# A decoder layer on eight cores: the last wait travels on the instruction on VectorE, ScalarE and GpSimd

**Profiler page.** The page is one execution under the profiler, slowest core; times in us unless marked ns, Lnnn a source line. Parts: engine busy times, 40 slices in busy tenths (PEclk is TensorE's granted clock), DMA queues, the critical chain, the costliest instruction groups (busy, mean ns, idle before and its releaser), DMA issues.

```text
span 474.1 us, 17071 instructions; the slowest of 8 cores (468.7 to 474.1 us)
## 1 busy us (share of the span) xinstructions
PE 406.8 (86%) x5856; PEld 297.6 (63%) x5856; DVE 360.7 (76%) x965; ACT 296.2 (62%) x597; POOL 142.7 (30%) x259
## 2 busy tenths in 40 slices
PE   6579898898899967797999999999999999886993
PEld 6447566565677855565667766776677666654451
DVE  4479898889974332568999998989999989897380
ACT  3468778688796556446666766676667666652122
POOL 2022322323311331112255325532543254224301
PEclk9899999999999998799999999999999999999796
DMA  7941141231222110000010011001100100000000
GB/s 163 321 150 22 14 68 15 60 54 27 30 53 25 35 40 9 24 22 3 24 37 16 22 36 35 20 20 35 35 17 22 36 13 12 4 12 12 1 11 24
DMA packets 42615, 18.72 MB, mean 39 GB/s; under 512 B 34082, under 2 KB 40482, under 8 KB 42404
## 3 DMA queue, kind: packets, MB, share of 16 engines
q1 hardware_dynamic: 42532, 17.64, 15.2%
HBM read 13.44 MB, written 4.19 MB: 37 GB/s over the span
## 4 chain that ended last, share of the span: by engine, by line
PE 45%; DVE 27%; issue 14%; ACT 8%; DMA 2%; DVEq 1%; POOL 1%; SPq 1%; ACTq 0%; POOLq 0%
DVE mx L1042 10%; PE scores L502 9%; PE work L301 6%; PE work L354 3%; ACT e L655 3%; PE work L517 3%; PE scores L330 3%; PE scores L373 3%; PE work L360 2%; PE work L492 2%; DMA wself<-w_self 2%; PE work L307 2%; PE work L291 2%; PE work L405 2%; DVE q L1018 2%
## 5 line engine op out<-in xcount | busy, mean ns | idle before, releaser
L1042 DVE TENSOR_REDUCE mx<-scores 128x8 bf16<-128x1024 f32 x64 | 76.4, 1218 | 2.6 <-PE scores L320 2.2
L502 PE MATMUL scores<-wgu,xqt 128*128 128x352 f16 x384 | 67.2, 313 | 0.0
L655 ACT ACTIVATE e<-scores 128x1024 f32<-128x1024 f32 x64 | 62.4, 1034 | 6.2 <-PE scores L337 5.9
L934 POOL TENSOR_TENSOR var_f<-mv_f,eps 128x1 f32<-128x1 f32 x16 | 6.7, 418 | 131.7 <-DVE mv_f L1140 131.7
L502 PEld LDWEIGHTS scores<-wgu,xqt 128*128 128x128 f16 x384 | 35.8, 98 | 15.9
L681 ACT ACTIVATE scores<-bias_kq 128x1024 f32<-128x1024 f32 x32 | 32.8, 1025 | 14.2 <-DVE mx L1042 14.1
L354 PE MATMUL work<-e,v 128*32 128x128 f32 x1024 | 36.7, 284 | 1.5 <-ACT e L655 0.8
L517 PE MATMUL work<-wdn,hqt 128*128 128x256 f16 x288 | 37.4, 277 | 0.0
L780 ACT ACTIVATE q<-work,qk_scale 128x256 f16<-128x256 f32 x64 | 28.5, 471 | 13.6 <-PE work L492 8.1
L768 ACT ACTIVATE hqt<-work 128x384 f16<-128x384 f32 x64 | 27.9, 487 | 12.7 <-PE work L523 9.5
L901 POOL TENSOR_TENSOR wnorm<-wnorm,wmagic 128x384 f32<-128x384 f32 x12 | 11.9, 996 | 69.4 <-DVE wnorm L1113 69.4
(11 more groups left out here) (166 smaller groups left out, 1016.9 us busy)
## 6 DMA issues: line engine op xcount, KB each, us to landing
wraw<-w_ffn SPq DMA_DIRECT2D x3, 768.0 KB, 14.8
x_o<-x SPq DMA_DIRECT2D x16, 128.0 KB, 2.2
ctx_dram<-ctx SPq DMA_DIRECT2D x16, 128.0 KB, 3.3
wraw<-ctxt SPq DMA_DIRECT2D x4, 512.0 KB, 5.5
att<-ctx_dram SPq DMA_DIRECT2D x16, 128.0 KB, 2.2
out<-y_sb SPq DMA_DIRECT2D x16, 128.0 KB, 1.7
xt_a<-xt SPq DMA_DIRECT2D x3, 512.0 KB, 16.3
wcross<-w_cross SPq DMA_DIRECT2D x1, 1024.0 KB, 18.4
```

Of the source, the lines that this page charges most:

```text
L502: ins = pe.matmul(scores[:, 2 * half + kind, 0:HALF], xqt16[:, x_part, c, :], wgu[:, w_part, c, at:at + HALF], start=(n + c == 0), stop=(x ...
L655: act.activation(t.e[:, 2 * pair:2 * pair + 2, :, :].rearrange("p g h n -> p (g h n)"), scores[:, 2 * pair:2 * pair + 2, :].rearrange("p g ...
L1042: dve.tensor_reduce(at[:, 2 * pair:2 * pair + 2, :, 0], scores[:, 2 * pair:2 * pair + 2, :].rearrange("p g (h k) -> p g h k", k=P), AX_X, ...
```

**Starting point.**

| measure | before |
|---|---|
| median of 3 runs | 475.44 us (475.0 to 475.56) |
| profiled execution | 475.68 us, span of the slowest core 474.1 us |
| TensorE matmul busy | 406.8 us (86%) |
| VectorE busy | 360.7 us (76%), 965 instructions |
| ScalarE busy | 296.2 us (62%), 597 instructions |
| GpSimd busy | 142.7 us (30%), 259 instructions |
| chain that ended last | TensorE 45%, VectorE 27%, issue 14%, ScalarE 8% |
| instructions in all | 17071 |

**Task.**

```python
def attn(x):      # self: scores + sigmoid(et_gate) * time_bias[clip(pos)] + is_gate
    Q, K, V = (heads(x @ W.T + b) for W, b in ((Wq, bq), (Wk, bk), (Wv, bv)))
    a = softmax(Q @ K.T / sqrt(16) + bias)
    context = (a @ V).transpose(0, 2, 1, 3, 4).reshape(B, T, D)   # heads mix with the batch
    return context @ Wo.T + bo

def xattn(x, ctx):
    q, (k, v) = heads(x @ Wq.T), heads(ctx @ Wkv.T)
    return merge(softmax(q @ k.T * 16 ** -0.5) @ v) @ Wout.T + bout

def fp4(x):       # blocks of 16 along the last axis
    scale = max(max(abs(block)) / 6, 1e-12)
    return grid[searchsorted(mid, abs(block / scale))] * sign(block) * scale

def ffn(x):
    h = silu(fp4(x) @ fp4(w_gate).T) * (fp4(x) @ fp4(w_up).T)
    return fp4(h) @ fp4(w_down).T

x = layernorm(x + attn(x))
x = layernorm(x + xattn(x, ctx))
x = layernorm(x + ffn(x))
```

**Patch.** A small wrapper stands between the program and three engines. It keeps a wait back until the next call: if that is another wait, the kept one is issued as a single instruction; if it is work, the work instruction itself carries the wait. TensorE's stream and the DMA queue's are as before, and all semaphores, values and the order of work stay.

```diff
+class Carrying:
+    def __init__(self, engine):
+        self.engine, self.last, self.room = engine, None, None
+    def wait_ge(self, semaphore, value):
+        if self.last is not None:
+            self.engine.wait_ge(*self.last)
+        self.last = (semaphore, value)
+    def carry(self, instruction):
+        if self.last is not None:
+            instruction._wait_ge(*self.last)
+        self.last = self.room = None
+        return instruction
+    def activation(self, *args, **kwargs):
+        return self.carry(self.engine.activation(*args, **kwargs))
...
         @block.scalar
-        def _(act):
+        def _(engine):
+            act = Carrying(engine)
...
         @block.gpsimd
-        def _(pool):
+        def _(engine):
+            pool = Carrying(engine)
...
         @block.vector
-        def _(dve):
+        def _(engine):
+            dve = Carrying(engine)
```

More of the change, by code:

```diff
@@ L79, with matmul, transpose, bn_aggr @@
 ).split()
+class Carrying:
[10 more added lines that the diff above has]
+        return instruction
+    def matmul(self, *args, **kwargs):
+        return self.carry(self.engine.matmul(*args, **kwargs))
+    def transpose(self, *args, **kwargs):
+        return self.carry(self.engine.transpose(*args, **kwargs))
+    def activation(self, *args, **kwargs):
+        return self.carry(self.engine.activation(*args, **kwargs))
+    def bn_aggr(self, *args, **kwargs):
+        return self.carry(self.engine.bn_aggr(*args, **kwargs))
+    def bn_stats(self, *args, **kwargs):
+        return self.carry(self.engine.bn_stats(*args, **kwargs))
+    def reciprocal(self, *args, **kwargs):
+        return self.carry(self.engine.reciprocal(*args, **kwargs))
+    def scalar_tensor_tensor(self, *args, **kwargs):
+        return self.carry(self.engine.scalar_tensor_tensor(*args, **kwargs))
+    def tensor_copy(self, *args, **kwargs):
+        return self.carry(self.engine.tensor_copy(*args, **kwargs))
+    def tensor_reduce(self, *args, **kwargs):
+        return self.carry(self.engine.tensor_reduce(*args, **kwargs))
+    def tensor_scalar(self, *args, **kwargs):
+        return self.carry(self.engine.tensor_scalar(*args, **kwargs))
+    def tensor_tensor(self, *args, **kwargs):
+        return self.carry(self.engine.tensor_tensor(*args, **kwargs))
+    def memset(self, *args, **kwargs):
+        return self.carry(self.engine.memset(*args, **kwargs))
 def build(nc, xt, x, ctxt, w_self, w_cross, w_ffn, small, out):
```

**Outcome.** Faster: a run takes 3.8% less time than it did.

The changed kernel takes 457.0 us (455.93 to 457.47, 4 runs) against 475.22 us for the kernel before (4 runs): a ratio of 0.9616, 95% interval 0.9593 to 0.9639, or 18.2 us less. Executions in which the cores of one die ran at a lower granted clock and took longer are left out of all times and ratios here.

A forecast was written before the change was run, and what follows sets the result against it. Bounds: VectorE-ScalarE hand-overs in self-attention (VectorE 36.20 of 40 us busy), TensorE later (150.82 of 160 us). Savings of 4.5, 2 and 2.8 us made 9 us, less 2 us gave 7 us: 468 us, 80% between 462 and 474 us.

The forecast's parts named there:

- the direction: Whole kernel: predicted faster, chance 0.86, against 0.08 within 0.2% and 0.06 slower.
- The price of one wait: Exposed hand-overs: a single wait costs 0.07 us at ScalarE's keys, about 0.10 us at the gate; summed with 0.07.
- two hand-overs in the chain of waits: ScalarE's keys to VectorE, and the wait before the gate's second product: 0.07 us and about 0.10 us a wait.
- four hand-overs between engines per step: Later part, 20 steps: residual, maxima, gate product and exponentials exposed, 5.6 us before halving.
- the weight rounding of the self-attention part: Five dependent VectorE instructions in each of 12 tiles: 4.2 us, of which half, 2 us, was counted.
- Halving the later part: Cross-attention and feed-forward steps: 5.6 us cut to 2.8 us because TensorE is nearly full there.
- The discount: Where the carried event comes last, the instruction must still be released after it: 2 us off, 9 to 7 us.
- four hand-overs a tile: Self-attention, 16 tiles: queries, context, maxima and seed exposed to VectorE or ScalarE, 0.07 us each, 4.5 us.
- The repeat of 7.7 us: Self-attention part: said to repeat every 7.7 us with four exposed hand-overs.
- The way to a slower kernel: Every hand-over: carried waits hold instructions back, saving repaid as a longer start; 477 us, slower given chance 0.06.

**Why the direction was right and the size was wrong.**

**Main cause.** A wait that is an instruction of its own is passed only after its event, and the work behind it is started only after that. On VectorE this made 0.10 to 0.11 us between two dependent instructions; with the wait on the instruction it is 0.03 to 0.04 us. This 0.07 us per wait, in long strings on VectorE above all, makes most of the 18.2 us: with VectorE's waits alone carried the kernel took 462.73 us, 12.6 us less. With all three engines carrying and a surplus single wait, long met, placed ahead of the first wait, so that the number of instructions was as before, it took 457.5 us; with the last wait kept single and an already met one carried, 474.74 us. A smaller part may go with TensorE's granted clock: of the 20.0 us between the two traced executions, about 17 us remain where the first stretch is taken as the median of the cores and the others are compared at equal clock.

**The price of one wait was right.** The prediction took 0.07 to 0.10 us from two hand-overs in the chain of waits and summed with 0.07. The runs show 0.07 us: VectorE's context stands 0.10 us behind the reciprocal with one single wait left and 0.17 to 0.18 us with two. GpSimd's variance-to-power gap went from 0.14 to 0.08 us.

**The count was wrong, and this is the step that failed.** For the 20 steps of the later part the prediction counted four hand-overs between engines per step, 5.6 us, and halved them to 2.8 us. It left out VectorE's waits on its own earlier instructions, though it had counted them, by half, in the weight rounding of the self-attention part. In 519 of VectorE's 895 waiting instructions the last wait is on VectorE itself. With these alone carried the kernel took 464.2 us, 10.4 us less by the ratio. In the 20 steps that made about 3.6 us at nearly equal clock, more by itself than the 2.8 us forecast for everything there.

**Halving the later part because TensorE is nearly full was wrong too.** Together these two mistakes put 2.8 us where the 20 steps lost 280.03 - 269.97 = 10.1 us, or about 8.8 us at equal clock. TensorE busy 150.82 of 160 us did not mean that the other engines were hidden. In each step it stops for VectorE's gate product and for ScalarE's exponentials: over eleven full steps 3.5 and 4.2 us before, 2.2 and 3.6 us after, and all its idle time there went from 11.0 to 7.7 us. These steps went from 174.07 to 169.72 us, 0.40 us a step, more than the 0.28 us that four hand-overs of 0.07 us make without any halving.

**One stage was forgotten.** The preparation of the cross-attention keys and values, in which ScalarE, GpSimd, VectorE and TensorE follow each other, went from 48.20 to 44.98 us. The granted clock was 0.96 before and 1.00 after; cores with 1.00 in both show 1.8 us that the sum did not hold.

**The discount had no ground.** 2 us were taken off because an instruction whose carried event comes last would still have to be released. That is just the case of VectorE's own strings, and there the release takes 0.03 to 0.04 us against 0.10 to 0.11 us. Over VectorE's timeline 147 gaps lay at 0.10 to 0.12 us before and 27 after. The run in which instructions carried a met wait came out at 0.9988 of the kernel before.

**The self-attention part came out, in part by luck.** The forecast for it was 4.5 us for four hand-overs a tile and 2 us for the weight rounding, 6.5 us; measured were 6.7 us from the start to the last maxima. By the medians of the eight cores, which lie 3 to 5 us apart in one execution, VectorE's waits on itself gave 3.5 us of it, where 2 us were counted, its other waits 2.5 us, and ScalarE's and GpSimd's 0.9 us: 3.4 us where 4.5 us were counted. The repeat of 7.7 us holds for the last tiles; those before mostly take 8.3 to 8.8 us, but the sum did not use it.

**The way to a slower kernel did not happen.** It was that a carried wait would hold its instruction back, so that the saving is paid again as a longer start. On VectorE the work stands 0.03 to 0.04 us behind its event with the wait carried and 0.10 to 0.11 us with a single one.

**How the engines share it.** With VectorE alone carrying the kernel took 462.73 us, with ScalarE and GpSimd alone 468.85 us. The gains of 12.6 and 6.5 us nearly add up to the whole, as gaps do that lie one after the other on the path. In the eleven full steps, at a clock of 1.00 on all cores of every run, it is otherwise: VectorE alone gave 1.8 us, ScalarE and GpSimd alone 1.4 us, all three 4.3 us. There part of either gain stays hidden until the other engines are quicker too. Which of ScalarE's and GpSimd's waits matter was not tested apart.

On the mechanism the Trainium skill, "Perfetto Trace Analysis", section "Per-engine timelines", says that a VectorE or ScalarE instruction with a wait is pushed into a wait queue and its sequencer is then free to decode the next, while an instruction that only the sequencer handles holds it until its semaphores are met. The trace agrees: 0.03 to 0.04 us behind the event for the first kind, 0.10 to 0.11 us for work behind the second. The Trainium skill, "VectorE: DVE Perf Modes", section "Rules for kernel authors", advises for chained VectorE operations to minimize their count and not the semaphores. The runs agree as far as the number goes: with as many instructions as before, the surplus waits ahead of the first wait, the gain was kept. The form of the waits mattered all the same: with operations and semaphores unchanged, VectorE's carried waits gave 12.6 us.

**What to carry to other kernels.**

Put the wait that comes last on the instruction itself, and count for it every dependent pair on one engine, not only the hand-overs between engines: a string of ten short dependent instructions has nine such gaps. Where an instruction has several waits, a single one costs time only if it stands between the event that comes last and the work, so the wait that is met last belongs on the instruction and the long-met ones ahead of it (in this kernel the context still carries the other one and stands 0.10 us behind its reciprocal; that order was not tried the other way round). An engine that is busy 94% of a stretch, as TensorE was here with 150.82 of 160 us, can still be stopped by gaps of the others; ask what each of its stops waits for before a gain is written off.

**What was not expected of the hardware.**

The cost of a wait goes by its place and not by its presence. 1,639 surplus waits ahead of the first wait of each waiting instruction left the time at 457.5 us; the same waits right ahead of the instruction, and so behind the first of two waits, made it 464.84 us; and the gaps on VectorE go by the number of single waits behind the event: 0.03 to 0.04 us with none, 0.10 to 0.11 us with one, 0.17 to 0.18 us with two.
